# Key and gate products of the last stage in 32 bits, without halves

## The edit

The key and gate products read the 32-bit mixed rows and the 32-bit weights directly, four and eight matmuls instead of twelve and twenty-four; each key bank is now finished before the next begins. The casts of xk and xr (ScalarE) and their low halves (VectorE) are gone, and so are the splits of two of the three weights. The mixed rows have two slots each, and the mix waits for the products that read the slot two rounds earlier. The value product keeps its halves.

```diff
+def feature_major_32(pe, banks, w, x, ready, free, wait):
+    wait()
+    for o in range(NF):
+        free(o)
+        for f in range(NF):
+            mm = pe.matmul(banks[o][:], w[:, f, o * P:(o + 1) * P], x[:, f, :], start=(f == 0), stop=(f == NF - 1))
+        mm.then_inc(ready, 1)
+
+def token_major_32(pe, banks, w, x, ready, free, wait):
+    wait()
+    for h in range(2):
+        free(h)
+        for t in (2 * h, 2 * h + 1):
+            for f in range(NF):
+                mm = pe.matmul(banks[h][:, (t % 2) * D:(t % 2 + 1) * D], x[:, f, t * P:(t + 1) * P], w[:, f, :],
+                               start=(f == 0 and t % 2 == 0), stop=(f == NF - 1), skip_group_check=True)
+        mm.then_inc(ready, 1)
...
-        self.xr = m.sb(f"{tag}_xr", [P, NF, CH])
-        self.xk = m.sb(f"{tag}_xk", [P, NF, CH])
+        self.xrs = [m.sb(f"{tag}_xr{c}", [P, NF, CH]) for c in range(2 if direct else 1)]
+        self.xks = [m.sb(f"{tag}_xk{c}", [P, NF, CH]) for c in range(2 if direct else 1)]
...
-        for dst, mu in ((self.xk, self.w["mu_k"]), (self.xr, self.w["mu_r"])):
+        if self.direct:
+            wait_pos(dve, self.k_ready, (u - 1) * NF)
+            wait_pos(dve, self.r_ready, (u - 1) * 2)
+        else:
             wait_pos(dve, self.lo_done, u * 2)
+        for dst, mu in ((self.xks[u % len(self.xks)], self.w["mu_k"]), (self.xrs[u % len(self.xrs)], self.w["mu_r"])):
...
     def pe_k(self, pe, u, free):
+        if self.direct:
+            feature_major_32(pe, self.banks[0:2], self.w["wk"], self.xks[u % 2], self.k_ready, free,
+                             lambda: pe.wait_ge(self.mixed, u * 2 * NF + NF))
+            return
...
-        w = {n: m.sb(f"fi_{n}", [P, 2, NF, D], F16) for n in w_names}
+        w = {n: m.sb(f"fi_{n}", [P, 2, NF, D], F16) for n in w_names[2:]}
...
-                if nxt >= 1:
-                    ffn.act_high(act, u + 1, 0)
-                    ffn.act_high(act, u + 1, 1)
...
-                if nxt >= 1:
-                    ffn.low(dve, u + 1, 0)
-                    ffn.low(dve, u + 1, 1)
                 ffn.dve_gate(dve, u)
                 ffn.dve_out(dve, u, xb[s])
```

More of the change, by code:

```diff
@@ L211, with __init__ @@
 class Ffn:
-    def __init__(self, m, tag, tr_banks, banks, v_banks, w, on_act=False):
+    def __init__(self, m, tag, tr_banks, banks, v_banks, w, on_act=False, direct=False):
         self.w, self.tr_banks, self.banks, self.v_banks = w, tr_banks, banks, v_banks
@@ L220, in __init__ @@
         self.diff = m.sb(f"{tag}_diff", [P, NF, CH])
-        self.xr = m.sb(f"{tag}_xr", [P, NF, CH])
-        self.xk = m.sb(f"{tag}_xk", [P, NF, CH])
+        self.direct = direct
+        self.xrs = [m.sb(f"{tag}_xr{c}", [P, NF, CH]) for c in range(2 if direct else 1)]
+        self.xks = [m.sb(f"{tag}_xk{c}", [P, NF, CH]) for c in range(2 if direct else 1)]
+        self.xr, self.xk = self.xrs[0], self.xks[0]
         self.tr = m.sb(f"{tag}_tr", [P, NT, D])
@@ L226, in __init__ @@
         self.rv = m.sb(f"{tag}_rv", [P, NT, D])
-        self.xk2, self.xr2, self.ka2 = [m.sb(f"{tag}_{n}2", [P, 2, NF, CH], F16) for n in ("xk", "xr", "ka")]
+        self.ka2 = m.sb(f"{tag}_ka2", [P, 2, NF, CH], F16)
+        self.xk2, self.xr2 = [None if direct else m.sb(f"{tag}_{n}2", [P, 2, NF, CH], F16) for n in ("xk", "xr")]
         self.hi_done, self.lo_done, self.ka_hi, self.ka_lo = m.sems(
@@ L287, in pe_k @@
     def pe_k(self, pe, u, free):
+        if self.direct:
+            feature_major_32(pe, self.banks[0:2], self.w["wk"], self.xks[u % 2], self.k_ready, free,
+                             lambda: pe.wait_ge(self.mixed, u * 2 * NF + NF))
+            return
         feature_major(pe, self.banks[0:2], self.w["wk"], self.xk2, self.k_ready, free, *self.waits(pe, u, 0))
     def pe_r(self, pe, u, free):
+        if self.direct:
+            token_major_32(pe, self.banks[2:4], self.w["wr"], self.xrs[u % 2], self.r_ready, free,
+                           lambda: pe.wait_ge(self.mixed, u * 2 * NF + 2 * NF))
+            return
         token_major(pe, self.banks[2:4], self.w["wr"], self.xr2, self.r_ready, free, *self.waits(pe, u, 1))
@@ L1299, in finish @@
         xb = [m.sb(f"fi_xb{i}", [P, NT, D]) for i in range(4)]
-        ffn = Ffn(m, "f2", bank[6:8], bank[0:4], bank[4:6], {"wr": w["ffn_wr"], "wk": w["ffn_wk"], "wv": w["ffn_wv"], **v})
+        ffn = Ffn(m, "f2", bank[6:8], bank[0:4], bank[4:6], {"wr": w32["ffn_wr"], "wk": w32["ffn_wk"], "wv": w["ffn_wv"], **v},
+                  direct=True)
         w_loaded, consts_set, x3_done = m.sems("f2_w_loaded f2_consts_set x3_done")
@@ L1373, in _ @@
             ffn.act_input(act, 0, 0)
-            ffn.act_high(act, 0, 0)
-            ffn.act_high(act, 0, 1)
             def body(u, b, c, s, gen, nxt):
@@ L1412, in _ @@
             ffn.ln.dve_apply(dve, 1, 1, xb[1])
-            ffn.low(dve, 0, 0)
-            ffn.low(dve, 0, 1)
             def body(u, b, c, s, gen, nxt):
```

## The program it belongs to

```python
x = x + recurrence(layernorm(x))
x = x + ffn(layernorm(x))
x = x + attention(layernorm(x))
x = x + ffn(layernorm(x))          # the last stage

def ffn(x):                         # x: (16, 1024, 256) float32
    x_prev = shift_by_one_token(x)
    xr = mu_r * x + (1.0 - mu_r) * x_prev
    xk = mu_k * x + (1.0 - mu_k) * x_prev
    r = sigmoid(xr @ W_r)
    k_act = square(relu(xk @ W_k))
    return r * (k_act @ W_v)
```

## The kernel as it stood

| what | value |
|---|---|
| time, median of 3 runs | 6122.83 us (6118.51 to 6122.87) |
| the profiled execution | 6114.85 us, span 6112.0 us |
| last stage, stretch 5800 to 5900 us: VectorE busy | 98.48 us of 100 |
| same stretch: TensorE matmul busy | 75.22 us |
| same stretch: ScalarE busy | 51.07 us |
| same stretch: granted TensorE clock | 0.86 of full |
| one stretch of 5902.47 us on, TensorE: transposes, then gate product (24 matmuls) | 1.04 us, 2.78 us |

### Its profile

How to read it: one execution, slowest core, us unless ns; L and a number is a source line. 1 busy time by engine, 2 the same in 40 slices (tenths; PEclk the granted TensorE clock), 3 DMA queues, 4 the chain that set the end, 5 groups by cost and what they waited for, 6 DMA issues and landing times. The chain is left out here.

```text
span 6112.0 us, 148685 instructions
## 1 busy us (share of the span) xinstructions
PE 5630.2 (92%) x58240; PEld 3146.2 (51%) x58240; DVE 4551.4 (74%) x7565; ACT 4499.7 (74%) x8306; POOL 4249.5 (70%) x4596
## 2 busy tenths in 40 slices
PE   4889999869999999999999999999999999998777
PEld 2555555525555555555555555555555555554445
DVE  5999999956767667667666677676667667775999
ACT  5888878737777777777777777777777777776555
POOL 3655555538888888888888888888888888885111
PEclk8999999979999999999999999999999999999888
DMA  1222222257777777777777777777777777774332
GB/s 44 74 87 90 91 87 85 78 162 220 221 221 219 221 223 219 222 219 224 221 220 223 219 222 222 218 221 219 222 216 222 221 218 222 216 224 149 104 111 90
DMA packets 835630, 1101.26 MB, mean 180 GB/s; under 512 B 69936, under 2 KB 780660, under 8 KB 834932
## 3 DMA queue, kind: packets, MB, share of 16 engines
q1 hardware_dynamic: 834932, 1091.77, 59.1%
HBM read 568.20 MB, written 523.23 MB: 179 GB/s over the span
## 5 line engine op out<-in xcount | busy, mean ns | idle before, releaser
L1116 DVE TENSOR_REDUCE at_mx_sb<-at_mx 128x1 f32<-128x512 f32 x4096 | 2633.4, 684 | 1152.9 <-PE at_mx L1192 1152.7
L1038 ACT ACTIVATE at_p<-at_st 128x512 f32<-128x512 f32 x4096 | 2226.2, 596 | 425.3 <-PE at_st L1162 394.9
L1013 POOL TENSOR_TENSOR at_pos<-at_win,at_one 128x384 f16<-128x384 f32 x2048 | 1694.8, 828 | 624.4 <-DMA at_win<-scr_tab 622.9
L1015 POOL TENSOR_TENSOR at_pos<-at_win,at_pos 128x384 f16<-128x384 f32 x2048 | 1878.9, 917 | 160.5
L1032 ACT ACTIVATE at_tab<-at_tab_bank 128x384 f32<-128x384 f32 x2048 | 1008.7, 493 | 622.1 <-PE at_tab_bank L1204 592.9
L1226 PE MATMUL at_o<-at_p,at_v 128*32 128x256 f32 x16384 | 1308.9, 391 | 0.2
L1179 PE MATMUL at_mx<-at_k,at_q 55*128 55x128 f16 (+3 forms) x6912 | 1029.1, 292 | 2.0 <-DVE at_mx_sb L1116 0.8
L1151 PE MATMUL at_st<-at_q,at_k 55*128 55x512 f16 (+3 forms) x6912 | 1017.6, 295 | 0.8 <-ACT at_p L1038 0.2
L1162 PE MATMUL at_st<-at_ident_h,at_pos 128*128 128x128 f16 x11264 | 966.7, 219 | 0.0
L1162 PEld LDWEIGHTS at_st<-at_ident_h,at_pos 128*128 128x128 f16 x11264 | 736.9, 98 | 75.0 <-issue 57.2
L1204 PE MATMUL at_tab_bank<-at_wt,at_q 51*128 51x384 f16 x2048 | 675.9, 330 | 93.9 <-DMA at_q<-scr_far 31.1
(11 more groups left out here) (187 smaller groups left out, 6540.9 us busy)
## 6 DMA issues: line engine op xcount, KB each, us to landing
scr_tab<-at_tab SPq DMA_DIRECT2D x1024, 384.0 KB, 3.5
at_win<-scr_tab SPq DMA_DIRECT2D x1024, 384.0 KB, 4.2
at_k<-scr_k SPq DMA_DIRECT2D x768, 64.0 KB, 3.0
scr_v<-pj_vp SPq DMA_DIRECT2D x32, 1024.0 KB, 5.3
at_v<-scr_v SPq DMA_DIRECT2D x128, 256.0 KB, 3.1
pj_xl<-in_x SPq DMA_DIRECT2D x32, 512.0 KB, 6.3
scr_x<-pj_xb SPq DMA_DIRECT2D x32, 512.0 KB, 2.9
at_q<-scr_q SPq DMA_DIRECT2D x256, 64.0 KB
```

The lines of the kernel that those rows point to most:

```text
L1013: pool.tensor_tensor(part[:, 0:TW], src[:], one[:].to_broadcast([P, TW]), ALU.mult).then_inc(tab_hi, 1)
L1015: pool.tensor_tensor(part[:, LO:WW], src[:], part[:, 0:TW], ALU.subtract).then_inc(tab_lo, 1)
L1038: act.activation(pt[s % PTS][:, hh * CH:(hh + 1) * CH], st[unit(n, s, hh) % RING][:], ACT.Exp)\
L1116: dve.tensor_reduce(mx[i // NT][:, kh, hh * NT + i % NT:hh * NT + i % NT + 1], mx_bank[unit(p, w, hh) % RING][:], AX_X, ALU.max, negate=True)\
```

## Timing with the edit

Change in run time: -0.24%.

| | before | after |
|---|---|---|
| median | 6120.96 us (20 runs, 6111.98 to 6126.93) | 6106.36 us (20 runs, 6093.83 to 6113.14) |
| profiled execution, span | 6114.85 us, 6112.0 us | 6101.71 us, 6099.9 us |
| mean round of the last stage | 14.17 us | 13.65 us |

The ratio is 0.9976 (95% interval 0.9969 to 0.9982). The mean round is the distance from the second difference (`f_diff`) of the stage to the last one, over the 30 rounds between: (6076.96 - 5667.53) / 30 after, (6090.24 - 5665.09) / 30 before. The rounds give 15.7 us. The end of the stage gives back 1.2 us (from the last difference on, 22.94 us against 21.76). In the profiled execution the attention stage, which is unchanged, ended some 2.8 us later, and the start of the last stage, up to its second difference, made up only 0.3 us of that. So the two profiled spans are 12.1 us apart.

A forecast was written before the change was run, and what follows sets the result against it. The prediction took a ring through TensorE, ScalarE and VectorE as the bound: 3.45 + 2.95 + 5.19 + 0.95 = 12.55 us a round. Gaining 1.6 us a round, 48 us over 30 rounds, it forecast 6075 us, range 6055 to 6110.

The forecast's parts named there:

- Taking two subtractions of 1.22 us from VectorE leaves it 11.75 us a round: Last stage: VectorE, busy 98.5 of 100 us, loses 1.219 and 1.218 us a round and alone needs about 11.75 us.
- The 32-bit products cost 3.45 us (key) and 3.5 us (gate) at full clock: TensorE, last stage: estimated 3.45 us for four key products and 3.5 us for eight gate products, 2.78 before.
- A ring of 12.55 us takes over from VectorE: Last stage: the chain from one difference to the next becomes longest, 12.55 us a round against VectorE's 11.75.
- its four terms: Key product 3.45 us, its end to difference 2.95, difference to ka's low half 5.19, value product's last eight matmuls 0.95.
- The ring's stretch from key product to difference: From key product's end to next difference: 3.46 us before, 2.95 after, one 0.5 us Relu moving under the product.
- The gap shrinks from 3 to about 1.5 us, and the clock holds: TensorE's idle time before the value product's last part shrinks from about 3 to 1.5 us; full clock expected there.
- Should the clock fall, a round is 14.0 us.: If TensorE's clock falls as before the change, about 1.5 us a round return: 14.0 us, 6116 us total.
- More work for TensorE might make it the bound.: Clock falls and 32-bit weight loads stretch the gate product; TensorE alone takes 14.6 us, 6137 us; chance of slower 0.06.
- Some 3 us more at the start, from casts and weight splits that are gone.: Start of the last stage: some 3 us gained from casts and two weight splits, set against a tail gaining nothing.
- The end of the stage, which was to gain nothing: Tail of the last stage: no gain claimed, set against some 3 us gained at the start.

## Looking back

### Why the prediction was wrong

The change made the kernel faster, as forecast, but by 14.6 us where 48 were forecast (6106.4 us against 6075). The main cause is TensorE's clock. A round is now set by a ring of waits that goes through three engines: VectorE's difference, its mixes and the low half of ka (the squared key), TensorE's last part of the value product and its key product, ScalarE's Relu, squares and copies, and back to the next difference. In 19 of 30 rounds the clock fell to 1.2 GHz behind an idle gap of TensorE of about 2 us, and the two TensorE parts of the ring ran partly at that level: 1.77 + 4.40 us instead of 1.05 + 3.45. With eight unused matmuls put into the gap the clock stayed at 1.00, every round took 12.5 to 12.7 us, and the kernel took 6071.5 us, close to the forecast. The 6106.4 us lie inside the stated range of 6055 to 6110, but near its slow end, and by a case that the prediction priced outside it (6116 us with the clock down).

Point by point:

- *Taking two subtractions of 1.22 us from VectorE leaves it 11.75 us a round.* Nearly right. With the key and gate products cut to one 16-bit product each, VectorE was busy for 294 of 300 us and the round took 11.95 us, 6044.8 us in all.
- *The 32-bit products cost 3.45 us (key) and 3.5 us (gate) at full clock.* Right: the key product took 3.45 us in the chain, and the gate's matmuls were busy for 3.62 us. At 2.4 GHz, 3.45 us are 8280 clock periods, 4.0 for each of the 4 x 512 columns of the 32-bit key product; eight unused 16-bit matmuls of 512 columns took 1.89 us, 1.1 a column. The Trainium skill, "FP8 and Floating Point Precision", TensorE Precision Notes, gives true FP32 four passes through the array; the trace agrees.
- *A ring of 12.55 us takes over from VectorE.* Right (its four terms add up to 12.54). The changed kernel with two and with eight unused matmuls in the gap shows rounds of 12.50 and 12.66 us in turn; the longer ones hold a 0.21 us copy by ScalarE, for every second chunk. The ring's stretch from key product to difference, forecast at 2.95 us, was 2.81 and 2.97.
- *The gap shrinks from 3 to about 1.5 us, and the clock holds.* This is the step that failed, and it failed in its first half. The gap was 1.94 and 2.10 us in turn. The prediction gave no sum for its 1.5 us: its own round of 12.55 us, less 0.95, 3.45, 1.04 and 3.5 us for the other pieces on TensorE and 1.92 us for the value product's first sixteen matmuls, leaves an estimated 1.7. With two unused matmuls that cut it to 1.5 to 1.7, the clock held in every round and the kernel took 6073.0 us: half a microsecond mis-sized cost 33 us. The Trainium skill, "TensorE: Matmul & The Clock Gate", says under "Why this matters for your kernels" that idle gaps between bursts of matmuls bring the clock down to half. These rounds agree in kind, but not in size: the page warns of longer gaps than the 1.94 and 2.10 us behind which the clock fell here, and the measurement decides.
- *Should the clock fall, a round is 14.0 us.* Nearly right as a size: such rounds took 14.1 to 14.4. But it was put as all or nothing, and it came in about two rounds of three.
- *More work for TensorE might make it the bound.* It did not. Leaving out half of the 32-bit gate product, 1.7 us of work a round, gave 6103.5 us, no measurable difference: this work lies off the ring.
- *Some 3 us more at the start, from casts and weight splits that are gone.* This failed too, at a small price, as the 6075 us (6122.8 less 48) did not count on it. From the end of the attention stage to the difference of the second round the profiled executions differ by 0.3 us: the two weight splits had run while VectorE would have waited for a transfer anyway (1.6 us of waiting before, 3.0 after). The end of the stage, which was to gain nothing, lost 1.2 us.

The account by rounds: before 14.17 us; VectorE alone would allow 11.95, a gain of 2.22. Of this the ring at full clock keeps 0.63 (12.58 us), the falling clock 1.07 (13.65 us), and 0.52 us a round arrive. In the kernel before, a raised clock gave nothing (6119.3 against 6119.9 us with twelve unused matmuls a round), as VectorE had no gap there. The change took the pace away from VectorE and so put a price on a clock that had been low all along (0.86 before).

### What to carry to other kernels

When work is taken from the engine that sets the pace, work out the next-longest ring through all engines, and price its TensorE parts at both clock levels, by the idle gap that stands before them. If the gap is near a length that has been seen to bring the clock down, lay out TensorE's timeline to a tenth of a microsecond, or treat both levels as likely; a few matmuls of no use in the gap, off the ring, can be worth more than the work saved (here 33 to 35 us against 14.6). TensorE work that fitted into a gap off the ring cost nothing here.

### What the runs showed of the hardware

- A gap of about 2 us before a stretch of dense work brought the clock from 1.00 to 0.50 in 19 rounds of 30 and left it up in the other 11, with the same instructions; gaps of 1.5 to 1.7 us left it up in all 30. The gap's length doesn't sort the falls by itself: behind 2.10 us the clock fell in 11 rounds of 15, behind 1.94 us in 8 of 15. Why one round falls and the next doesn't stays open.
- A weight load of 128x128 in 32 bits took 190 ns (gate product) and 240 ns (key product, part of it at the low clock; 190 ns at full clock) on average, against 102 ns in 16 bits, and did not show in the key product's 3.45 us.
- GpSimd's addition on 128x4 elements, which no kernel here changes, took 976 to 1094 ns on average in the three kernels whose VectorE has almost no gap (before, before with unused matmuls, 16-bit products) and 199 to 201 ns in the four whose VectorE waits right after handing it its input. A busy VectorE alone is not the cause: in the kernel before, one addition at 5649.21 us took 280 ns while VectorE normalized. What makes the difference wasn't tested.
